# Mixture-of-experts units: route weights from broadcasting DMAs instead of a selecting matmul, and weight splits on other engines

## The edit

The selecting matmul, its matrix and the bf16 parts are gone. The route weights are transposed in fp32, stored to DRAM, and for each unit read back by two DMAs that repeat one expert's row over 64 partitions (512 KB each) into a ring of four SBUF buffers. POOL multiplies silu(gate) by that buffer; DVE then multiplies by up, once. The next unit's weights are split in the third step of each unit: high parts on ACT, low parts on DVE.

```diff
@@ Route, route_vector @@
-    step(dve.tensor_copy(r.parts[:, :, 0, :], r.route[:, :, :]))
-    step(dve.tensor_tensor(r.rest[:, :, :], r.route[:, :, :], r.parts[:, :, 0, :], ALU.subtract))
-    step(dve.tensor_copy(r.parts[:, :, 1, :], r.rest[:, :, :]))
-    dve.tensor_tensor(r.parts[:, :, 2, :], r.rest[:, :, :], r.parts[:, :, 1, :],
-                      ALU.subtract).then_inc(r.parts_ready, 1)
@@ moe, gpsimd @@
-            split(2, 0)
-            with pool.Fori(1, PAIRS) as pair:
-                split(pair * 2 + 1, 1)
-                split(pair * 2 + 2, 0)
+            def unit(turn, i, last):
+                for b in range(B):
+                    n = (turn * ROUTE_RING + i + 1) * B + b
+                    if b == 0:
+                        pool.wait_ge(route_loaded[i], turn * 32 + 32)
+                    pool.wait_ge(silu_done, n + 1)
+                    pool.tensor_tensor(gated[:, b % 2, :], gated[:, b % 2, :], route_wide[:, i, b, :],
+                                       ALU.mult).then_inc(gated_ready, 1)
+            routed_units(pool, unit)
@@ moe, tensor @@
-                    slots = [(3 * b + i) % 4 for i in range(3)]
-                    pe.wait_ge(inner_ready, n - 1)
-                    gate_up(b, buf, 0, slots[0], gate_done)
-                    pe.wait_ge(silu_done, n)
-                    gate_up(b, buf, 1, slots[1], up_done)
-                    pe.wait_ge(up_used, n)
-                    pe.matmul(k.ps[:, slots[2], :],
-                              k.sel[0:ROUTE_ROWS, bass.ds(p - 1, 1), :].rearrange("r a c -> r (a c)"),
-                              k.routeT[0:ROUTE_ROWS, b, :], start=True, stop=True).then_inc(routed, 1)
+                    slot = 2 * (b % 2)
+                    pe.wait_ge(silu_done, n - 1)
+                    gate_up(b, buf, 0, slot, gate_done)
+                    pe.wait_ge(inner_ready, n - 1)
+                    gate_up(b, buf, 1, slot + 1, up_done)
@@ moe, scalar: after silu and the rounding of step n-1 @@
+                    if b == 2 and not last:
+                        p = turn * ROUTE_RING + i + 1
+                        gu, down = raw_unit(p + 1)
+                        act.wait_ge(down_done, p * B)
+                        act.copy(w.gu_high[:, i % 2, :], gu)
+                        act.copy(w.down_high[:, i % 2, :], down).then_inc(high_ready, 1)
@@ moe, vector @@
-                    dve.wait_ge(silu_done, n + 1)
-                    dve.wait_ge(up_done, n + 1)
-                    dve.tensor_tensor(gated[:, b % 2, :], gated[:, b % 2, :], k.ps[:, (3 * b + 1) % 4, :],
-                                      ALU.mult).then_inc(up_used, 1)
                     low_part(n - 1, (b + 3) % B)
-                    dve.wait_ge(routed, n + 1 - B)
-                    dve.wait_ge(up_used, n + 1)
+                    dve.wait_ge(gated_ready, n + 1 - B)
+                    dve.wait_ge(up_done, n + 1)
                     dve.wait_ge(inner_low_ready, n - 1)
-                    dve.tensor_tensor(inner[:, b % 2, :], gated[:, b % 2, :], k.ps[:, (3 * b + 2) % 4, :],
+                    dve.tensor_tensor(inner[:, b % 2, :], gated[:, b % 2, :], k.ps[:, 2 * (b % 2) + 1, :],
                                       ALU.mult).then_inc(inner_ready, 1)
+                    if b == 2 and not last:
+                        p = turn * ROUTE_RING + i + 1
+                        gu, down = raw_unit(p + 1)
+                        dve.wait_ge(high_ready, p)
+                        dve.tensor_tensor(w.gu_low[:, i % 2, :], gu, w.gu_high[:, i % 2, :], ALU.subtract)
+                        dve.tensor_tensor(w.down_low[:, i % 2, :], down, w.down_high[:, i % 2, :],
+                                          ALU.subtract).then_inc(weights_ready, 1)
@@ moe, sync @@
+            for b in range(B):
+                sp.wait_ge(r.ready, b + 1)
+                sp.dma_start(route_dram[:, b, :], k.routeT[:, b, :]).then_inc(route_stored, 16)
+            sp.wait_ge(route_stored, 16 * B)
+            for p in range(1, units):
+                i = (p - 1) % ROUTE_RING
+                if p > ROUTE_RING:
+                    sp.wait_ge(inner_ready, (p - ROUTE_RING + 1) * B)
+                for half in range(2):
+                    sp.dma_start(route_wide[64 * half:64 * half + 64, i, :, :],
+                                 route_dram[2 * (p - 1) + half].partition_broadcast(64)
+                                 ).then_inc(route_loaded[i], 16)
```

More of the change, by code:

```diff
@@ L36 @@
 EPS = 1e-5
-BF16_ONE = 0x3F80
 PARTS = 3
@@ L42 @@
 SLOT_E = 32
-ROUTE_ROWS = PARTS * SLOT_E
+ROUTE_RING = 4
 COLS = {}
@@ L367, in _ @@
                          ).then_inc(k.side_loaded, 16)
-            sp.dma_start(k.sel[:, :, :], k.sel_dram).then_inc(k.side_loaded, 16)
-            sp.dma_start(k.ident16[:, :], k.ident16_dram).then_inc(k.side_loaded, 16)
             sp.dma_start(k.media[0:C, :, :], k.ctx_dram.rearrange("b c d -> c b d")
@@ L579, in __init__ @@
         self.step = m.sem("route_step")
-        self.parts_ready = m.sem("route_parts_ready")
+        self.chosen_ready = m.sem("route_chosen_ready")
         self.turned = m.sem("route_turned")
@@ L589, in __init__ @@
         self.route = m.sb("route", [P, T, SLOT_E])
-        self.rest = m.sb("route_rest", [P, T, SLOT_E])
-        self.parts = m.sb("route_parts", [P, T, PARTS, SLOT_E], BF16)
         if groups:
@@ L642, in route_vector @@
     step(dve.reciprocal(r.inverse[:, :], r.total[:, :]))
-    step(dve.scalar_tensor_tensor(r.route[:, :, 0:e], r.chosen[:, :, :], SCALE,
-                                  r.inverse[:, :].unsqueeze(2).broadcast_to([P, T, e]), ALU.mult, ALU.mult))
-    step(dve.tensor_copy(r.parts[:, :, 0, :], r.route[:, :, :]))
-    step(dve.tensor_tensor(r.rest[:, :, :], r.route[:, :, :], r.parts[:, :, 0, :], ALU.subtract))
-    step(dve.tensor_copy(r.parts[:, :, 1, :], r.rest[:, :, :]))
-    dve.tensor_tensor(r.parts[:, :, 2, :], r.rest[:, :, :], r.parts[:, :, 1, :],
-                      ALU.subtract).then_inc(r.parts_ready, 1)
+    dve.scalar_tensor_tensor(r.route[:, :, 0:e], r.chosen[:, :, :], SCALE,
+                             r.inverse[:, :].unsqueeze(2).broadcast_to([P, T, e]), ALU.mult,
+                             ALU.mult).then_inc(r.chosen_ready, 1)
 def route_tensor_logits(pe, k, r, gate, xT, b, bank):
@@ L667, in route_tensor_turn @@
 def route_tensor_turn(pe, k, r, b, bank):
-    out = k.ps[:, bank, :].bitcast(BF16)
     for q in range(QT):
-        last = pe.transpose(out[0:ROUTE_ROWS, q * P:(q + 1) * P],
-                            r.parts[:, b * QT + q, :, :].rearrange("p c e -> p (c e)"), k.ident16[:, :])
+        last = pe.transpose(k.ps[0:SLOT_E, bank, q * P:(q + 1) * P], r.route[:, b * QT + q, :], k.ident[:, :])
     last.then_inc(r.turned, 1)
@@ L754, in _ @@
                                   ALU.mult).then_inc(sem["q_ready"], 1)
-            dve.wait_ge(k.side_loaded, 48)
+            dve.wait_ge(k.side_loaded, 16)
             dve.wait_ge(sem["beta_ready"], 2)
@@ L899, in moe @@
         yT = m.sb("yT", [P, B, S])
-        gate_done, up_done, routed = m.sem("gate_done"), m.sem("up_done"), m.sem("routed")
+        route_wide = m.sb("route_wide", [P, ROUTE_RING, B, S])
+        route_dram = k.route_dram[1 if store else 0]
+        gate_done, up_done, route_stored = m.sem("gate_done"), m.sem("up_done"), m.sem("route_stored")
+        gated_ready = m.sem("gated_ready")
+        route_loaded = [m.sem(f"route_loaded{i}") for i in range(ROUTE_RING)]
         silu_done, up_used, inner_ready = m.sem("silu_done"), m.sem("up_used"), m.sem("inner_ready")
@@ L907, in moe, with routed_units, raw_unit @@
         PAIRS = (units - 1) // 2
+        TURNS = (units - 1) // ROUTE_RING
+        def routed_units(eng, unit):
+            with eng.Fori(0, TURNS - 1) as turn:
+                for i in range(ROUTE_RING):
+                    unit(turn, i, False)
+            for i in range(ROUTE_RING):
+                unit(TURNS - 1, i, i == ROUTE_RING - 1)
+        def raw_unit(p):
+            return (weight(k, name + "gu")[:, bass.ds(p * 2 * D, 2 * D)],
+                    weight(k, name + "down")[:, bass.ds(p * D, D)])
         @block.gpsimd
@@ L930, in _ @@
             shared_inner(3)
-            def split(p, buf):
-                pool.wait_ge(down_done, (p - 1) * B)
-                split_unit(pool, k, name + "gu", name + "down", p, buf, high_ready, 2 * (p - 2), weights_ready)
-            split(2, 0)
-            with pool.Fori(1, PAIRS) as pair:
-                split(pair * 2 + 1, 1)
-                split(pair * 2 + 2, 0)
+            def unit(turn, i, last):
[7 more added lines that the diff above has]
+            routed_units(pool, unit)
         @block.tensor
@@ L986, in _ @@
                     down_step(b - 2, b - 2, 0, True)
-            pe.wait_ge(r.parts_ready, 1)
+            pe.wait_ge(r.chosen_ready, 1)
             pe.wait_ge(silu_done, B)
@@ L1013, in high_part, with unit @@
```

(40 more changed lines are left out.)

## The program it belongs to

```python
shared = silu(x @ ws_gate) * (x @ ws_up) @ ws_down
g = einsum('th,ehm->etm', x, w_gate)          # h = 128, m = 64
u = einsum('th,ehm->etm', x, w_up)
eo = einsum('etm,emh->eth', silu(g) * u, w_down)
routed = einsum('te,eth->th', route, eo)      # route: tokens x experts, zero where not chosen
return routed + shared
```

## The kernel as it stood

| what | value |
|---|---|
| median of three runs | 1221.61 us (1217.04 to 1222.33) |
| profiled execution | 1217.16 us, span 1215.0 us |
| busy share PE / DVE / ACT / POOL | 85% / 77% / 63% / 27% |
| window 279 to 353 us (routed steps, layer 0) | PE 73.49 us busy, DVE 60.95, ACT 34.85, POOL 13.43; granted clock 1.00 |
| window 1057 to 1204 us (routed steps, layer 1) | PE 146.68 us busy, DVE 121.23, ACT 70.41, POOL 28.76; granted clock 1.00 |
| window 1046 to 1057 us (routes of layer 1) | PE 4.11 us busy of 11.00; granted clock 0.57 |
| layer 1: the route weights' last multiplication (L643) starts, lasts | 1048.91, 0.69 us |
| layer 1: the first gate matmul of a routed unit starts | 1054.83 us |
| the gated product's second factor (L1062), mean of one | 0.68 us |
| DMAs, issue to landing | 256 KB store 2.5 us; 2048 KB load 14.3 us |

### One profiled run, no edit

How to read it: one execution, slowest core, us unless ns; L and a number is a source line. 1 busy time by engine, 2 the same in 40 slices (tenths; PEclk the granted TensorE clock), 3 DMA queues, 4 the chain that set the end, 5 groups by cost and what they waited for, 6 DMA issues and landing times. The chain is left out here.

```text
span 1215.0 us, 19346 instructions
## 1 busy us (share of the span) xinstructions
PE 1036.3 (85%) x5390; PEld 767.5 (63%) x5390; DVE 939.7 (77%) x1785; ACT 771.0 (63%) x2009; POOL 322.5 (27%) x508
## 2 busy tenths in 40 slices
PE   6899997659974288886369999999999996699998
PEld 3566664547753255554357888888888885477775
DVE  5899998686879388888857777777777775788886
ACT  5999996454435299996236666666666663444443
POOL 5200001241115100002534334334343333311220
PEclk9655555878986599999569999999999997799999
DMA  9000000000001623300000000000000000000001
GB/s 351 17 1 1 1 1 1 0 1 1 0 1 26 110 31 29 39 0 0 1 1 1 1 1 0 0 0 0 0 0 0 1 1 1 1 1 0 0 0 35
DMA packets 17823, 19.84 MB, mean 16 GB/s; under 512 B 3131, under 2 KB 17007, under 8 KB 17391
## 3 DMA queue, kind: packets, MB, share of 16 engines
q1 hardware_dynamic: 17775, 19.27, 7.2%
HBM read 15.86 MB, written 3.41 MB: 16 GB/s over the span
## 5 line engine op out<-in xcount | busy, mean ns | idle before, releaser
L551 ACT ACTIVATE banks<-banks,a_minus_max 128x512 f32<-128x512 f32 x256 | 171.1, 1275 | 4.3 <-DVE a_minus_max L439 4.3
L439 DVE TENSOR_REDUCE a_minus_max<-banks 128x2 f32<-128x1024 f32 x128 | 156.2, 1224 | 18.6 <-PE banks L463 8.0
L1625 POOL TENSOR_SCALAR e_probs<-e_probs,e_inverse 128x589 f32<-128x589 f32 x128 | 97.5, 762 | 227.1 <-DVE e_inverse L1866 227.1
L551 ACT ACTIVATION_READ_ACCUMULATOR banks<-banks,a_minus_max 128x1 f32 x256 | 152.0, 823 | 0.0
L1788 ACT ACTIVATE e_probs<-banks,e_minus_max 128x589 f32<-128x589 f32 x128 | 95.8, 749 | 62.5 <-DVE e_minus_max L1870 62.5
L1369 ACT ACTIVATE dh_probs<-banks,dh_minus_max 128x256 f32<-128x256 f32 x256 | 118.0, 478 | 5.7 <-DVE dh_minus_max L1335 4.2
L1879 DVE TENSOR_TENSOR e_turned_low<-banks,e_turned_high 128x512 fp32r<-128x512 f32 x128 | 88.3, 691 | 32.9 <-ACT e_turned_high L1799 30.4
L1335 DVE TENSOR_REDUCE dh_minus_max<-banks 128x1024 f32 (+1 forms) x64 | 78.1, 1222 | 37.1 <-PE banks L1261 35.3
L463 PE MATMUL banks<-a_k_high,a_head_high 32*128 32x512 f32 x256 | 98.4, 770 | 4.8 <-ACT banks L551 2.5
L1870 DVE TENSOR_REDUCE e_minus_max<-banks 128x1 f32<-128x589 f32 x128 | 97.6, 763 | 4.0 <-PE banks L1660 3.9
L1676 PE MATMUL banks<-k_ident,e_probs 128*128 128x128 f32 (+1 forms) x640 | 95.8, 273 | 1.0 <-DVE e_turned_low L1879 0.9
(11 more groups left out here) (353 smaller groups left out, 2873.9 us busy)
## 6 DMA issues: line engine op xcount, KB each, us to landing
k_w<-in_w SPq DMA_DIRECT2D x1, 3280.0 KB, 21.6
d_q_stack<-split_scratch SPq DMA_DIRECT2D x24, 128.0 KB
k_w<-in_w SPq DMA_DIRECT2D x1, 2048.0 KB, 14.3
k_w<-in_w SPq DMA_DIRECT2D x1, 1992.0 KB, 9.8
split_scratch<-d_split_parts SPq DMA_DIRECT2D x4, 384.0 KB, 5.7
d_k_stack<-split_scratch SPq DMA_DIRECT2D x24, 64.0 KB
k_x<-in_x SPq DMA_DIRECT2D x4, 256.0 KB, 3.8
out<-k_x SPq DMA_DIRECT2D x4, 256.0 KB, 2.5
```

Source lines behind the costliest of these rows:

```text
L439: dve.tensor_reduce(minus_max[:, i, :], k.ps[:, 2 * slot:2 * slot + 2, :], AX_X, ALU.max, negate=True).then_inc(sem["max_ready"], 1)
L551: last = act.activation(k.ps[:, 2 * slot + side, :], k.ps[:, 2 * slot + side, :], ACT.Exp, bias=minus_max[:, i, side:side + 1], accum_out= ...
L1625: pool.tensor_scalar(at, at, inverse[:, q:q + 1], 1.0, ALU.mult, ALU.mult).then_inc(sem["normed"], 1)
```

## Expected

TensorE was taken to set the pace, with the gate-to-down chain and POOL's hold on DVE limiting the gain: 2 to 3 us gained in the steps against about 6 us lost at the starts, giving 1225 us, range 1207 to 1243.

## On the chip

Change in run time: +2.0%.

The changed kernel takes 1243.24 us (median of 4 runs, 1239.87 to 1247.73); the kernel before took 1219.59 us beside it. The ratio is 1.0196, with a 95% interval of 1.0152 to 1.0240: about 24 us slower. The profiled execution of the changed kernel, 1247.73 us with a span of 1245.9, is the longest of its four, and that of before, 1217.16, nearly the shortest, so the two traces differ by 30.9 us of span where the medians differ by 24.

What follows compares the result with a forecast made beforehand.

Steps and rivals of the forecast that it cites:

- the likeliest side: Whole kernel: slower was given 0.42, within 0.5% 0.31, faster by over 0.5% 0.27.
- Nine matmuls a step instead of ten: Routed steps on TensorE: without the selecting matmul a step takes 2.07 us instead of 2.30, 22 us at most over 96 steps.
- POOL's product keeps DVE waiting: Routed steps: each low part, having two SBUF operands, falls behind the next step's POOL product; a step takes about 2.13 us.
- a longer way from gate to down: Gate to the down product two steps later: some 4.2 us with handovers, where two steps of 2.07 us are 4.14.
- Once per unit the split adds: Weight split, once per unit: some 0.45 us on DVE and 0.2 us on ACT in the gate-to-down chain.
- A unit comes to about 9.1 us: Unit of four routed steps: about 9.1 us against 9.2, so 2 to 3 us gained over 24 units.
- The starts cost about 6 us together: Start of each mixture: store 2.5 us and first load 5 to 7 us precede POOL's product; 2 to 4 us lost per layer.
- a lower clock after TensorE's stall: Start of each mixture: part of the 2 to 4 us lost per layer comes from a lower clock after the stall.
- The other side: Routed steps: POOL's hold mostly falls into slack, steps run at 2.08 us, 21 us come back less 6, giving 1207 us.

## Afterwards

### Why the prediction was wrong

The forecast was 1225 us with a range of 1207 to 1243, and slower as the likeliest side at 0.42. The kernel took 1243.24 us, 2.0% more than before: the side was right, the size was not, and the time fell just outside the range.

The main cause of the outcome: the low parts of the next unit's weights (the "low weights") are made on VectorE (DVE) while GpSimd (POOL) runs its new product, and POOL's product holds them back, 1.28 us for 256 columns instead of 0.42; TensorE waits for them at each unit's border, 15.7 us in layer 1. With the low weights issued ahead of DVE's product with up instead of behind it, and nothing else changed, the kernel took 1223.00 us instead of 1243.24. With the split left out it took 1218.94 us. The kernel before, with only the weight split moved from POOL to ScalarE (ACT) and DVE, took 1219.65 us, and with a POOL product added to it whose result nobody used 1250.4 us. The second part of the cost is the start of the mixtures, from the last route multiplication to DVE's last product of the first routed step: 10.8 us more in the two traces.

Point by point:

- *Nine matmuls a step instead of ten save at most 22 us over 96 steps.* Right as a bound. With the split left out a unit of four steps took 8.62 us, against 9.20 before and 8.28 for nine matmuls, and the steps of both layers together 11.4 us less than before.
- *POOL's product keeps DVE waiting, and a step without the split takes about 2.13 us.* Right in size: four such steps would be 8.52 us, and 8.62 were measured. The hold was read from one subtraction of the trace before, 1.77 us beside a POOL product and 0.69 us alone. The forecast also had a longer way from gate to down (4.2 us where two steps are 4.14), and no run tells what part of the 0.34 us above nine matmuls comes from which.
- *Once per unit the split adds 0.45 us on DVE and 0.2 us on ACT.* This is the step that failed. It adds 9.98 - 8.62 = 1.36 us, so a unit comes to 9.98 us and not 9.1. The 0.45 us are less even than the two low weights take alone, 0.42 and 0.28 us. Above all, the hold that I had counted for the low part of each step I didn't count for them, though I had named them with it. Issued 0.29 us after POOL's product had begun, 256 columns took 1.28 us instead of 0.42. The next unit's first matmul waits for these weights, 1.14 us at one border read in the trace, and the forecast had no term for that wait. Over 24 units the missed (9.98 - 9.1) us are about 21 us, more than the 18 us between 1225 and 1243. In the two traces the routed steps, first to last, grew by 15.6 us where a gain of 2 to 3 was forecast.
- *A unit comes to about 9.1 us, 2 to 3 us gained in all.* The sum was rounded down: its own terms give 4 x 2.13 + 0.65 = 9.17 us, under 1 us gained over 24 units. This is small beside the 1.36 us.
- *The starts cost about 6 us together.* Mis-sized: 10.8 us, 3.4 in layer 0 and 7.4 in layer 1. In layer 1 the store took 3.5 us from the last copy to the first load's issue where 2.5 were forecast, and the first unit's loads 7.7 us where 5 to 7 were. With the later units' loads held back until the first pair had landed, the pair took only 0.3 us less. Its own two loads land one after the other: in that run the first landed 4.6 us after its issue, and the second, issued 0.55 us later, took 6.4 us.
- *Part of that cost is a lower clock after TensorE's stall.* The clock was lower, as forecast: after 6.40 us of idle time TensorE's granted clock was 0.50, the level of 1.2 GHz, from 1077 to 1083 us in layer 1. Its cost falls in the first unit of the steps, not in the start. With the split left out, that unit took 10.0 us in layer 1 where the others took 8.6, so the clock costs at most about 1.4 us a mixture there.
- *The other side, 1207 us, if POOL's hold mostly falls into slack.* It didn't. It asked for steps of 2.08 us, a unit of 8.3. Without any split a unit took 8.62 us, and with the low weights placed before POOL's product 8.86, the steps 4.6 us less in all than before; even then the starts leave the kernel at 1223.00 us, 0.3% slower than before.

The hold fits a sentence of the Trainium skill, "SBUF — State Buffer", section "SBUF: two separate sides": VectorE and GpSimd share one pair of SBUF ports that is locked for a whole instruction, and a VectorE operation with two SBUF inputs needs it. The traces agree: beside GpSimd's product 0.42 us became 1.28, ending 0.29 us after that product, while VectorE's product with a PSUM operand stayed at 0.68 us. In one point the measurement decides otherwise: the section has any GpSimd operation that reads SBUF block such a VectorE operation. With GpSimd's product replaced by scalings with one SBUF operand, 256 columns took 0.42 us inside a scaling of 1.16 us, and 512 columns took 0.87 us instead of 0.69 inside one of 1.49 us, and ended before it did.

The Trainium skill, "GPSIMD Engine Reference", section 3.1, puts GpSimd's elementwise sum of two fp32 tensors, measured at 2048 columns, at 1.96 times VectorE's time. Here a product of 512 columns takes 1.29 us, and a VectorE subtraction of two SBUF operands and 512 columns takes 0.69 us alone. That is a factor of 1.9: the product is long enough to cover over half of each 2.07 us step.

The starts of the two layers lose different amounts (3.4 and 7.4 us). Of the 4.0 us between them, 1.8 are the store, 3.5 us in layer 1 against 1.7 in layer 0, and 0.4 the loads; layer 0 also drops bf16 steps that ran beside POOL, one of them 1.77 us long. What stays open is why the store is long in layer 1, where it took 1.7 us too in the run with the later loads held back, by an edit that doesn't touch it; and how long the way from silu to up may get before it alone sets the step. With two scalings on POOL it was 2.9 us long and a unit took 11.85 us.

### What to carry to other kernels

Before moving a product to GpSimd, list the VectorE operations that have two SBUF operands and may fall beside it. Each can then take nearly the length of GpSimd's product more, however short it is itself (here 0.42 us became 1.28 to 1.50), and whatever waits for it waits too. Where such an operation stands in VectorE's order can be worth more than what it costs alone: moving two short ones ahead of a product gave 20 us back. And a value that is spread through DRAM costs its store and its first load once at each start, 11 us net over the two starts here, which a saving per step must first earn.

### What the runs showed that I had not expected

- A GpSimd product whose result nobody uses made the kernel 30.8 us slower (1219.65 to 1250.4 us).
- A GpSimd scaling by a constant, fp32 to fp32, took 1.16 us for 384 columns and 1.49 to 1.56 for 512, where one of 589 columns with a per-row factor takes 0.76 us in the same kernel.
- Two loads of 512 KB, each repeating one row over 64 partitions, took 7.3 to 7.7 us from the first one's issue to the first use, and 7.0 to 7.4 us where they were alone on the queue. One such load landed after 4.5 us at the least.
- The low weights of 128 columns took 1.36 us where they were issued 0.06 us after a GpSimd product had begun, and 0.28 us where they were issued 0.1 us ahead of one.
